# Second causal loop of a decoder: batch 1's norm rows scaled by ScalarE, and its turn and projections moved one place sooner

**Trace summary.** The page is one execution under the profiler, slowest core; times in us unless marked ns, Lnnn a source line. Parts: engine busy times, 40 slices in busy tenths (PEclk is TensorE's granted clock), DMA queues, the critical chain, the costliest instruction groups (busy, mean ns, idle before and its releaser), DMA issues. The chain is left out here.

```text
span 648.7 us, 12237 instructions
## 1 busy us (share of the span) xinstructions
PE 582.6 (90%) x4284; PEld 346.2 (53%) x4299; DVE 348.4 (54%) x1579; ACT 359.8 (55%) x861; POOL 113.9 (18%) x208
## 2 busy tenths in 40 slices
PE   8888987989989798897898898999998789999998
PEld 4534444434446344464444444677646547777677
DVE  6777775655652667448777574655434353312112
ACT  2767786747770587514778574543283454533441
POOL 3277000005550255400700001000000010000000
PEclk9998998999999999996989799999999989999999
DMA  7600000000000000025000000000000000000000
GB/s 218 202 1 2 2 2 1 3 0 2 2 1 1 2 1 1 2 70 190 2 2 3 1 2 1 1 2 1 1 2 0 1 2 0 2 1 17 0 1 18
DMA packets 9598, 12.29 MB, mean 19 GB/s; under 512 B 2361, under 2 KB 7105, under 8 KB 9281
## 3 DMA queue, kind: packets, MB, share of 16 engines
q1 hardware_dynamic: 9536, 11.50, 5.8%
HBM read 10.97 MB, written 0.52 MB: 18 GB/s over the span
## 5 line engine op out<-in xcount | busy, mean ns | idle before, releaser
L1481 DVE CUSTOM_DVE_ANT_0 rest<-bank,con 128x128 bf16<-128x128 f32 (+3 forms) x256 | 112.7, 488 | 50.5 <-PE bank L423 44.3
L952 ACT ACTIVATE pT<-bank 128x512 f32<-128x512 f32 (+1 forms) x192 | 91.3, 533 | 26.5 <-PE bank L441 26.2
L1659 DVE SCALAR_TENSOR_TENSOR x<-bank,gate,x 128x128 f32<-128x128 f32 x128 | 36.2, 345 | 107.1 <-PE bank L684 106.8
L1074 ACT ACTIVATE wide<-bank,cols 128x512 f32<-128x512 f32 x64 | 43.5, 687 | 50.9 <-PE bank L673 50.8
L684 PEld LDWEIGHTS bank<-values_x,wide 128*128 128x128 f32 x512 | 59.5, 192 | 7.2 <-issue 6.9
L423 PE MATMUL bank<-qkT 64*128 64x128 bf16 (+3 forms) x256 | 56.0, 318 | 7.7 <-DVE top L1481 4.2
L1016 ACT ACTIVATE pT<-pT,xneg 128x154 f32<-128x154 f32 x128 | 53.0, 416 | 17.7 <-DVE xneg L1538 14.6
L684 PE MATMUL bank<-values_x,wide 128*128 128x128 f32 x512 | 59.6, 275 | 0.0
L673 PE MATMUL bank<-zT,early 128*128 128x512 f32 x128 | 59.6, 609 | 0.0
L1258 POOL TENSOR_TENSOR ln_r<-ln_var,ln_pow 128x4 f32<-128x4 f32 x12 | 12.1, 1011 | 240.4 <-DVE ln_var L1303 240.4
L1538 DVE CUSTOM_DVE_ANT_0 pT<-bank,mask 128x154 f32<-128x154 f32 x128 | 35.1, 312 | 30.7 <-PE bank L576 30.3
(11 more groups left out here) (265 smaller groups left out, 980.4 us busy)
## 6 DMA issues: line engine op xcount, KB each, us to landing
early<-in_we SPq DMA_DIRECT2D x1, 2048.0 KB, 8.1
w_l<-in_w SPq DMA_DIRECT2D x1, 1024.0 KB, 6.6
x<-in_x SPq DMA_DIRECT2D x2, 256.0 KB, 3.6
early<-in_xWk SPq DMA_DIRECT2D x1, 512.0 KB, 6.3
early<-in_xWv SPq DMA_DIRECT2D x1, 512.0 KB, 7.3
early<-in_xWq SPq DMA_DIRECT2D x1, 512.0 KB, 8.1
early<-in_xWo SPq DMA_DIRECT2D x1, 512.0 KB, 7.1
con<-in_con SPq DMA_DIRECT2D x1, 384.0 KB, 4.3
```

Source lines behind the costliest of these rows:

```text
L952: af(pT[:, g % 3, hh, at:at + w], bank[4 + m % 3][:, 0:w], ACT.Exp)\
L1074: ins = af(hT[:, m % 8, :], bank[2 + m % 4][:], ACT.Silu, bias=be1[:, f:f + 1])
L1481: v.tensor_tensor_reduce(s_scr[:, i % 2, 0:w], bank[1 + n_item % 3][:, 0:w], causal[:, TOK - w:TOK], 1.0, LOWEST, ALU.add, ALU.max, top[:, ...
```

**Timings so far.**

| what | value |
|---|---|
| median of 3 runs | 649.61 us (648.09 to 651.38) |
| profiled execution, its own time | 650.46 us |
| its span | 648.7 us |
| TensorE busy | 582.6 us (90%) |
| ScalarE busy | 359.8 us (55%) |
| VectorE busy | 348.4 us (54%) |
| GpSimd busy | 113.9 us (18%) |
| TensorE's granted clock, 288 to 296 us, 298 to 306 us, 308 to 324 us | 1.00, 0.50, 1.00 |

**Reference program.**

```python
x = x + _L0_attn_ref(_layernorm(x), ...)
x = x + _L0_xattn_ref(_layernorm(x), ctx_1024, ctx_1024, mask, ...)
x = x + _L0_ffn_ref(_layernorm(x), L0_ffn_ln1_w, L0_ffn_c_attn_w, ...)   # this one
...
def layernorm(x, w):
    m = x.mean(-1, keepdims=True)
    v = x.var(-1, keepdims=True)
    return (x - m) * jax.lax.rsqrt(v + EPS) * w
# inside _L0_ffn_ref; its argument x is normed already, so two norms stand in a row
x = x + attention(layernorm(x, ln1_w), c_attn_w, c_proj_w)
x = x + moe_mlp(layernorm(x, ln2_w), router_w, w1, w2)
```

**Change tried.** The two row scalings of batch 1 go from VectorE to ScalarE (`scale_rows`), as `row * r + offset` with `offset = -mean * r`; VectorE computes `r` and the offset (`scale_and_offset`). The first inverse root is finished after maximum 2 (counted from 0) instead of 7, the second norm's statistics are taken after maximum 6 instead of 9, its root is finished after maximum 9, and the weight is multiplied in after maximum 12; before, root, scaling and weight all came after maximum 15. The turn of z and the three parts of the projection each move one place forward: the turn from the third to the first part of pair 0, the heads from the three parts of pair 1 to the second and third part of pair 0 and the first of pair 1. Three semaphores that announce constants become one, with the counts waited for adapted.

```diff
+        ln_off = sb("ln_off", [P, NT])
...
-        setup = sem("setup")
-        rope_ready = sem("rope_ready")
+        constants = sem("constants")
...
-        zeroed = sem("zeroed")
+        scale_ready, rows_scaled = sem("scale_ready"), sem("rows_scaled")
...
 # TensorE
                     scores(g, 0)
                     raw_scores(at, 2)
+                    if s == 2 and g == 0:
+                        late_rows()
                     if s == 2 and g == 1:
-                        late_heads(0)
+                        late_heads(2)
...
                     scores(g, 1)
                     raw_scores(at + 2, 2)
-                    if s == 2 and g == 1:
-                        late_heads(1)
+                    if s == 2 and g == 0:
+                        late_heads(0)
...
                     scores(g, 2)
                     raw_scores(at + 4, 2)
                     if s == 2 and g == 0:
-                        late_rows()
-                    if s == 2 and g == 1:
-                        late_heads(2)
+                        late_heads(1)
...
 # ScalarE
+                def scale_rows(b, src, dst, times):
+
+                    act.wait_ge(scale_ready, times)
+                    for t in range(NT):
+                        ins = af(dst[:, NT * b + t, :], src[:, NT * b + t, :], ACT.Identity,
+                                 bias=ln_off[:, t:t + 1], scale=ln_r[:, t:t + 1])
+                    ins.then_inc(rows_scaled, 1)
...
                 copy_qkT(0)
                 copy_qkT(1)
+                if s == 2:
+                    scale_rows(1, x, y, 1)
                 copy_qkT(2)
                 if s == 0:
                     inverse_rms(s, 1)
                 copy_qmT(0)
+                if s == 2:
+                    scale_rows(1, y, z, 2)
...
                     exps(g, 0)
+                    if s == 2 and g == 0:
+                        copy_zT(s, 1, z_bank[s, 1])
                     if s == 2 and g == 1:
-                        copy_late(0)
+                        copy_late(2)
...
                     exps(g, 1)
-                    if s == 2 and g == 1:
-                        copy_late(1)
+                    if s == 2 and g == 0:
+                        copy_late(0)
...
                     exps(g, 2)
                     if s == 2 and g == 0:
-                        copy_zT(s, 1, z_bank[s, 1])
-                    if s == 2 and g == 1:
-                        copy_late(2)
+                        copy_late(1)
...
 # VectorE
+                def scale_and_offset():
+
+                    dve.wait_ge(root_out, roots[0])
+                    dve.wait_ge(root_in, roots[0])
+                    inverse_root(ln_r[:], ln_r0[:], ln_var[:], ln_t[:])
+                    v.scalar_tensor_tensor(ln_off[:], ln_mv[:, :, 0], -1.0, ln_r[:], ALU.mult, ALU.mult)\
+                        .then_inc(scale_ready, 1)
+
                 for n_item in range(LEAD):
                     maximum(n_item)
-                    if s == 2 and n_item == 7:
-                        norm_end(1, x, y, True)
-                    if s == 2 and n_item == 9:
+                    if s == 2 and n_item in (2, 9):
+                        scale_and_offset()
+                    if s == 2 and n_item == 6:
+                        dve.wait_ge(rows_scaled, 1)
                         norm_begin(1, y, True)
+                    if s == 2 and n_item == 12:
+                        dve.wait_ge(rows_scaled, 2)
+                        zb = z[:, tiles(1), :]
+                        v.tensor_tensor(zb, zb, ln1_w.unsqueeze(1).to_broadcast([P, NT, P]), ALU.mult)\
+                            .then_inc(z_ready, 1)
...
                         maximum(n_item)
-                        if s == 2 and n_item == 15:
-                            norm_end(1, y, z, True, ln1_w, z_ready)
```

More of the change, by code:

```diff
@@ L358, in causal_attention @@
                     pe.wait_ge(pre_done, LATE)
-                    pe.wait_ge(setup, 1)
-                    pe.wait_ge(zeroed, 1)
+                    pe.wait_ge(constants, 3)
+                    pe.wait_ge(constants, 1)
                     pe.wait_ge(S("v_copied"), NB)
@@ L885, in copy_qkv @@
                     nc.scalar.copy(qk_b[:, b, 1, rows_t, :], src[:, 1]).then_inc(S(f"qk{b}_copied"), 1)
-                act.wait_ge(zeroed, 1)
+                act.wait_ge(constants, 1)
                 for t in some:
@@ L1242, in make_constants @@
                 link(ins)
-                pool.sem_inc(rope_ready, 1)
+                pool.sem_inc(constants, 1)
                 nc.gpsimd.tensor_copy(ident_bf[:], ident)
                 loaded(pool, "half")
-                nc.gpsimd.tensor_copy(halves[:].rearrange("p a n -> p (a n)"), flat[:, 0:4 * P]).then_inc(setup, 1)
+                nc.gpsimd.tensor_copy(halves[:].rearrange("p a n -> p (a n)"), flat[:, 0:4 * P]).then_inc(constants, 1)
             nc.gpsimd.memset(v9[:, :, :, :, HD:VW], 1.0)
@@ L1250, in _ @@
             nc.gpsimd.memset(vr, 0.0)
-            blank(qs_b[0], ks_b[0]).then_inc(zeroed, 1)
+            blank(qs_b[0], ks_b[0]).then_inc(constants, 1)
             make_constants()
@@ L1443, in prepare @@
                     half = HD // 2
-                    dve.wait_ge(rope_ready, 1)
+                    dve.wait_ge(constants, 2)
                     for i in range(2):
@@ L1740, in _ @@
                 next_input(0, b)
-            dve.wait_ge(zeroed, 1)
+            dve.wait_ge(constants, 1)
             causal_attention(0)
```

**Effect.** The kernel now needs 0.8% less time.

The changed kernel takes 646.38 us (median of 21 runs, 642.37 to 655.58) against 650.11 us before (21 runs); the ratio is 0.992, with a 95% interval of 0.990 to 0.995, which is 3.3 to 6.8 us faster. The ratio leaves out three of the changed kernel's executions (653.5 to 655.6 us) that were over 1.5% above its fastest; by the medians of all 21 the gain is 3.7 us. The span of the profiled execution fell from 648.7 to 642.8 us.

What follows compares the result with a forecast made beforehand. VectorE was taken as the limit from 289 to 303 us, TensorE from 304 to about 320 us. Gains of 1.8 us (1.4 + 0.4) and 0.8 us made 2.6 us: 647.0 us predicted, range 644.2 to 650.2.

Steps and rivals of the forecast that it cites:

- The predicted time, 647.0 us, and the direction: Whole kernel: 647.0 us, range 644.2 to 650.2; faster by over 0.5% has 0.35, within 0.5% 0.56, slower 0.09.
- the first term: Second causal loop's start: 1.8 us gained, 1.4 us from VectorE's relief and 0.4 us from the turn of z.
- the second: Slots at 321.00 and TensorE's 2.05 us wait: GpSimd's preparation, moved 4 to 5 us sooner, collides less; 0.8 us gained.
- The scaling taken off VectorE: VectorE, 289 to 303 us: 1.8 us less work, 0.4 us wait for GpSimd's root, 1.4 us left; ScalarE's scalings free.
- The turn of z in TensorE's waiting time, and the sum of both: TensorE at 303.51: the 1.11 us turn moves into waiting for VectorE; only 0.4 us added, making 1.8 us.
- GpSimd's collision with the slots: Slots at 321.00, TensorE's wait at 323.30: batch 1's preparation, moved sooner, meets other slots; lesser collision counted as 0.8 us.
- The way to the other side, a slower kernel at 651.5 us: Second loop: norm statistics delay turned queries, half-clock projections in first pair, collision returns in pair without slack; about 651.5 us.

**Why the prediction was right, and which terms were mis-sized.**

In this part the loop is timed by TensorE's turns of queries and keys, one for each of the 16 pairs, counted from one and timed from the first; each such time is from one profiled execution. The pairs are counted from zero. Slots are VectorE's two small operations at the end of a pair's maxima.

The main cause of the gain is that GpSimd's preparation of batch 1's heads no longer stands in the way of the slots of pair 4. Between the sixth and the eighth turn this is worth 2.65 us of the 4.04 us that the loop got shorter: 1.53 us up to the seventh turn, where TensorE's wait for these slots fell from 2.05 to 0.22 us, and 1.12 us up to the eighth, where a half-clock stretch behind that wait is gone. It was shown from both sides. With nothing changed in the old kernel but GpSimd's start, 1.7 us later, the loop to its eighth turn got 2.37 us shorter. With nothing changed in the new kernel but GpSimd's start put back to where it had stood to these slots, the wait was 2.02 us again and the loop to its eighth turn got 3.30 us longer.

- **The predicted time, 647.0 us, and the direction.** Measured were 646.38 us, and 3.3 to 6.8 us of gain by the ratio (3.7 us by the medians). The forecast gain of 2.6 us was too small. The chances leaned to a change within 0.5%, and it was 0.8%. That the time itself was met to 0.6 us is in part luck: the first term was too large, the second much too small, and 1.83 us of the profiled difference lie outside the loop.
- **The scaling taken off VectorE.** Two scalings of 1.11 us less two small operations were to give 1.8 us, less 0.4 us of waiting for GpSimd's early root. The operations took 0.16 us each and the wait was 0.35 us, as counted. What was left out is that VectorE then waits for ScalarE: nothing was charged for ScalarE's scalings, and it should have been 0.50 us, since ScalarE needs 1.65 us for four tiles and the weight comes right behind. Putting the scaling back on VectorE in the changed kernel cost 1.21 us, against 1.4 us counted.
- **The turn of z in TensorE's waiting time, and the sum of both.** The prediction added 0.4 us, to 1.8 us in all. The trace has 1.39 us at the sixth turn, although TensorE waited 0.90 us for the rows ahead of the moved turn. With the turn and the projections put back at their old places, 0.72 us of it stayed; with the scaling put back on VectorE instead, 0.18 us. The two together give more than each alone.
- **GpSimd's collision with the slots.** This is the term that was mis-sized: 0.8 us were counted and 2.65 us were found. The prediction saw the slow slots and the wait of 2.05 us behind them, but took a good part of that wait to come back elsewhere and priced the wait alone. Elsewhere, at the slots of pair 2, it came back with 0.94 us, inside the first part of the loop, and at the slots of pair 4 0.22 us were left. The clock of 0.57 from 324 to 328 us, which had stood behind the old wait, rose to 1.00, and no term was there for it.
- **The way to the other side, a slower kernel at 651.5 us.** Its parts were all there: the fourth turn came 0.60 us later, the first projection took 2.07 us at the half clock, and a collision came in pair 2. But by the fifth turn the loop was 1.25 us ahead.

The contention itself: a VectorE slot operation of about 0.2 us took 1.12 us and ended 0.04 us after the GpSimd subtraction beside it, and the next one took 1.08 us and ended 0.05 us after the next subtraction. VectorE's maxima, which read one operand from PSUM, took 0.69 us for 128x512 beside GpSimd's work and without it. By the Trainium skill, "SBUF — State Buffer", Who interferes with whom, GpSimd shares a pair of ports with VectorE, and whoever comes first holds it for the whole instruction; it names VectorE operations with two SBUF inputs or in a two-port mode as those that contend. The traces agree for the maxima and for the second slot operation, which reads two tiles. The first reads one; that it ran in a two-port mode would fit, but no row shows the mode.

The clock behind a wait is less certain than the wait. In the second loop the half clock followed the wait for the slots of pair 4 in all three profiles with 2.02 to 2.05 us and in none of the four with 0.22 to 0.83 us. The first causal loop, whose code no experiment touched, has such a wait too; in the old kernel the second slot operation ahead of it took 1.09 us and ended 0.05 us after a GpSimd subtraction. TensorE, kernel before and then after:

```profile
61.38 0.51 PE L409 MATMUL bank<-ident_bf,slots 128*128 128x128 bf16 x4 [1.67 <-DVE slots L1489]
```

```profile
60.15 0.40 PE L409 MATMUL bank<-ident_bf,slots 128*128 128x128 bf16 x4 [1.68 <-DVE slots L1501]
```

From 60 to 70 us the granted clock was 0.83 before and 1.00 after. All seven profiles have this wait, 1.64 to 1.69 us; a half-clock stretch followed in four and not in three. So the 1.12 us are what one pair of profiles shows, and need not be there in every execution.

What stays open. The half clock at the start of the loop lasted some 10 us before and little over 3 us after; how much of the first 1.39 us is due to that was not separated. The loop explains 4.04 us, and the interval of the whole reaches from 3.3 to 6.8 us. The 1.83 us by which the changed kernel's profiled execution was ahead when the loop began can't be laid to the merged semaphores: the old kernel with GpSimd's later start, which has the old semaphores, was as fast through the first loop (83.50 us from its first to its last turn, against 83.51 us in the changed kernel and 85.66 us in the old one). In these two the clock was 1.00 all through that loop; in the old one it was 0.83 from 60 to 70 us, 0.95 from 90 to 100 and 0.88 from 100 to 110.

**What to carry to other kernels.**

When work on one engine moves, ask first where a third engine's work will come to lie: here the place of a 12 us GpSimd preparation against two VectorE operations of 0.2 us was worth more than the 2.2 us of work that left VectorE. A delay of that engine by one semaphore is the cheapest experiment, and it may give as much as the change itself. Count TensorE's clock as a term of its own behind a wait, and as an uncertain one: a wait of 2.05 us was followed by a half-clock stretch that cost another 1.12 us, waits of 0.80 and 0.83 us at the same place by none, and waits of about 1.65 us in the first loop by one in four of seven profiles. That wait in the first loop is the same collision, and it is still in the changed kernel.

**What the runs showed of the hardware.**

- The same code ran with and without a half-clock stretch. In the second loop, from the eighth to the sixteenth turn, five of the seven kernels (the one before, the one after and the five variants) took 49.4 or 49.5 us, and the two in which GpSimd starts at the 29th raw score 47.0 us; the whole difference lies where batch 0 is projected out, with the same waits of TensorE of 1.35 and 1.2 us in both. There TensorE's row (us, busy time and count, granted clock, DMA share, GB/s) is, for the changed kernel and then for the old one with the later start:

```profile
355.00:370.00 15.00, 12.36 (x128) 0.77 0.00 1
```

```profile
355.00:370.00 15.00, 11.17 (x134) 1.00 0.00 1
```

  In the first loop, which no experiment touched, the same place fell either way: 83.5 us for three kernels, 84.3 us for two, and 85.6 to 85.7 us for two. Whether the later start brings the better case in the second loop, or luck does, one profile each can't tell. Two executions of the changed kernel took 642.4 us at a mean granted clock of 0.992, where its profiled one took 644.64 us at 0.987: the better case, there or elsewhere, comes without the later start as well.
- ScalarE took 1.65 us for four 128x128 fp32 tiles with a scale and a bias for each partition, where VectorE took 1.11 us for its subtract and multiply. Moving work to the slower engine still paid, since ScalarE had been idle for 2.35 us and for 3.79 us at the places where the two scalings went.
